# Attention with a paged cache: key pages turned once and kept in DRAM, against keys turned for every batch

## The chip, the core and the metric

The kernel runs on one core of a Trainium2 chip. The metric is the device time of one execution, in microseconds (us). Of the engines, PE is TensorE (matmuls and transposes; PEld its weight loads), DVE is VectorE, ACT is ScalarE, POOL is GpSimd and SP is SyncE, which here only issues transfers. Each engine works through its own list of instructions in order and waits at semaphores.

## What is computed

For 8 batches of 128 rows of 512 numbers the reference computes a layer of attention and, on its result, a linear layer with low-rank experts; both add their input.

```python
q, k, v = x Wq, x Wk, x Wv          # 32 query heads, 8 key/value heads of 128
q, k = rope(rmsnorm(q)), rope(rmsnorm(k))
kc, vc = k_cache[block_table], v_cache[block_table]   # 16 pages of 32 slots for each batch, of 64 pages
scores = q . [kc, k] / sqrt(128)    # 512 cached and 128 new keys, four query heads for each key head
scores = where(valid, scores, -1e30)
x = x + (softmax(scores) . [vc, v]) Wo
x = x + x W + 2 * (two best of 8 experts, gated)
```

The block table gives each batch 16 page numbers between 0 and 63, the same for all eight key heads; the 64 pages of a head are shared by the batches.

## The kernel before

**Order of the work.** A pair g = 8 * head + batch stands for one key head with its four query heads in one batch; there are G = 64, and step s finishes pair s while it prepares s + 1 and s + 2. All engines have their own hand-written list for a step; the order below is fixed by those lists. Precision is kept by splitting every matmul operand into a high part (rounded, written by ACT) and a low part (the rest, written by DVE with `low`, line 860); a product is three passes, high by high, high by low, low by high (`three_passes`, lines 327 to 329).

**PE in a step** (its `step`, line 1426): scores of heads 0 and 1 (line 1389), projection of the queries of s + 2, scores of head 2, values of step s - 1, scores of head 3, transposes of the probabilities of heads 0 to 2 (line 1400), output product Y of s - 1, then `turn_queries(s + 1)` (line 1368), `turn_cached_keys(s + 1)` (line 1375, four transposes of 128 by 128), `turn_new_keys(s + 1)` (line 1342), projection of keys and values of s + 2, transposes of head 3's probabilities and of the probabilities of the new keys (line 1409).

**PSUM.** One bank serves the projected queries "Q", then "T0", "QT" and "T3" in turn: the turned queries and the transposed probabilities of head 3 follow one another there, so the latter wait (`wait_bank`) for `d_qt`, DVE's low part of the turned queries. "KTC" shares a bank with "T1". The scores have two pairs of banks of their own, `ps_s`, and the turned new keys a corner of them.

**ACT at the end of a step:** exponentials and normalisation of head 3, the split of one piece of the next head's weights (`w_split`, line 582), `turned_queries` (666), `cached_keys` (670), `new_keys` (674), head 3's probabilities (690). **DVE there:** the add of Y into y (1076), `qt_lo`, `kt_lo` of the cached and of the new keys, low parts of the probabilities.

**Cached pages.** `kv` holds, for each key head, page and slot, one row of 1 KB: 128 key and 128 value numbers. For pairs 0 to 11 POOL fetches the 512 rows with four indirect gathers (`gather`, `gather_dma`, lines 489 and 497) after its low part of the values, `v_lo` (539, 540). From pair 12 on (`GATHERED`) SP copies them page by page (`cached_pages`, line 427): 16 transfers of 32 rows, the page numbers read into registers. Both write `kv_raw[:, g % 2]`, a buffer of two, with the slots on the partitions; so PE must turn the keys (feature onto the partitions) for every pair.

```python
def cached_pages(g):
    wait(sp, pe_ktc, g - 2)
    wait(sp, p_v, g - 2, 2)
```

**SP in a step:** one piece of the next head's weights and one of the output weights (each once DVE has split the piece two before), the cached pages of s + 2, the split x of s + 4 (`fetch_x`, once the keys of s + 2 are projected).

**The front.** PE runs `WARM` = 14 products on zeros (line 1492), then waits for the first split of x. DVE makes the tables of angles from the constants, with `less_turns` (line 1167) and the splits of the first weights between them; ACT makes sines, their negatives and cosines (lines 615, 620, 626), squares for the norm (661), and splits. The constants arrive in three transfers on ACT's queue (lines 791 to 793).

**The tail.** After the last step come the second layer's products for the batches 2 to 7, with the turn of the last batch's x (`final_turn`, line 1278) inside `second_layer(5)`, then `turn_gated` (1512), `experts_alone` and `lora`.

Of the kernel before, what the change touches and what calls it, by code (L numbers as in the profile page):

```python
# [91 lines left out]
GATHERED = 12  # L92
WARM = 14
# [6 lines left out]
def attention_lora(nc, xT, x, wqkv, wo, kv, normw, kpos, consts, ints, w1, wB, out):  # L100
    with ExitStack() as ctx:
# [14 lines left out]
        kv_raw = sb("kv_raw", [P, 2, CT, 2 * D])  # L116
        y = sb("y", [P, B, HID])
        mask = sb("mask", [P, B, KEYS], BF16)
        cos = sb("cos", [P, B, HALF])
        sin = sb("sin", [P, B, D])  # L120
# [82 lines left out]
        s_ints, s_small, s_ident, s_nw, s_kpos = sem("ints_landed"), sem("small_consts_landed"), sem("identity_landed"), sem("norms_landed"), sem("key_numbers_landed")  # L203
# [9 lines left out]
        s_pages = [sem("pages0_landed"), sem("pages1_landed")]  # L213
# [42 lines left out]
        def wait_kv(eng, g):  # L256

            if g < GATHERED:
                eng.wait_ge(s_kv[g % 2], 16 * CT * (g // 2 + 1))
            else:  # L260
                eng.wait_ge(s_pages[g % 2], 16 * NPP * ((g - GATHERED) // 2 + 1))
# [107 lines left out]
        def _(sp):  # L369
# [45 lines left out]
            def cached_pages(g):  # L415

                wait(sp, pe_ktc, g - 2)
                wait(sp, p_v, g - 2, 2)
                pages = kv.rearrange("(n s) d -> n s d", s=PSIZE)
                for part in range(PPT):  # L420
                    at = slice(part * PSIZE, (part + 1) * PSIZE)
# [27 lines left out]
            for s in range(G):  # L449
                if s == 0:  # L450
                    keep_x(2)
                    keep_x(3)
                    natural_x(0)
                if s + 1 in W_MID:
                    w_load(W_MID[s + 1])
# [15 lines left out]
                if GATHERED <= s + 2 < G:  # L471
                    cached_pages(s + 2)
# [9 lines left out]
        def _(pool):  # L482
# [3 lines left out]
            def gather(g):  # L486

                pool.wait_ge(d_rows, 1)
                nc.gpsimd.tensor_scalar(rows[:, g % B, :], rows[:, g % B, :], float(PAGES * PSIZE), None,
                                        ALU.add).then_inc(p_rows, 1)  # L490

            def gather_dma(g):
                wait(pool, p_rows, g)
                wait(pool, pe_ktc, g - 2)
                wait(pool, p_v, g - 2, 2)
                for t in range(CT):
                    pool.indirect_dma_start(kv_raw[:, g % 2, t, :], None, kv[:, :],
# [62 lines left out]
        def _(act):  # L560
# [170 lines left out]
            def step(s):  # L731
# [15 lines left out]
                if has(g2):  # L747
                    queries(g2)
# [840 lines left out]
```

## Time and profile before

| | |
|---|---|
| median of 3 runs | 1159.44 us (1159.27 to 1160.16) |
| the profiled execution | 1159.95 us |
| its span | 1158.2 us |
| busy share of PE, ACT, DVE, POOL | 99%, 80%, 79%, 48% |
| granted clock of PE over the span | 0.996 of full speed |
| DMA | 87,021 packets, 98.31 MB |

The profile is of one execution; times in it count from the start of its span. An instruction's line of the timeline gives its start, its length, its engine and line, what it writes and reads, and in brackets how long the engine was idle before it and which engine's work ended that. Matmuls overlap, so their starts tell more than their lengths. A group that names line 860 is a split's low part, whatever the operand.

### The profile page before, as it was taken

How to read it: one execution, taken by the hardware profiler on the slowest of the kernel's cores; microseconds unless marked ns; L12 is line 12 of the kernel's file. 1: busy time of each engine (PE TensorE's matmuls, PEld its weight loads, DVE VectorE, ACT ScalarE, POOL GpSimd, SP SyncE). 2: the span in 40 equal slices, each digit the busy share in tenths (PEclk: the TensorE clock that was granted, in tenths of full speed). 3: DMA queues.
4: the chain of work that ended last, by engine and by line, in shares of the span. 5: the costliest groups of instructions: out<-in, count | busy, mean ns of one | idle time of the engine just before them, and what ended most of it. 6: DMA issues, size and time to landing. Idle time of an engine off the chain costs nothing.

```text
span 1158.2 us, 23310 instructions
## 1 busy us (share of the span) xinstructions
PE 1144.2 (99%) x6940; PEld 1031.4 (89%) x6940; DVE 910.0 (79%) x1883; ACT 925.4 (80%) x1833; POOL 551.5 (48%) x573
## 2 busy tenths in 40 slices
PE   7999999999999999999999999999999999999998
PEld 6899988989989998998998999999899899899997
DVE  6988888787778778778778777877877877777756
ACT  5888887888888888888888888888888888887751
POOL 4677766454454444445445445444534544544400
PEclk8999999999999999999999999999999999999999
DMA  6423333232222223233232223322322232321001
GB/s 224 153 92 106 126 95 97 57 88 77 78 87 90 68 87 92 65 88 89 67 88 87 84 73 88 93 63 88 90 67 88 86 80 75 85 82 53 22 2 73
DMA packets 87021, 98.31 MB, mean 85 GB/s; under 512 B 19056, under 2 KB 66032, under 8 KB 86768
## 3 DMA queue, kind: packets, MB, share of 16 engines
q1 hardware_dynamic: 84016, 90.40, 26.2%
q0 software_dynamic: 2304, 6.29, 1.9%
q8 instruction: 57, 0.93, 0.3%
q14 instruction: 68, 0.56, 0.2%
q10 hardware_dynamic: 576, 0.13, 0.1%
HBM read 90.45 MB, written 6.29 MB: 84 GB/s over the span
## 4 chain that ended last, share of the span: by engine, by line
PE 94%; DVE 3%; ACT 1%; issue 1%; DMA 0%; POOL 0%; ACTq 0%; DVEq 0%; POOLq 0%
PE ps_s L1389 19%; PE ps_w L327 19%; PE ps_w L328 19%; PE ps_w L329 19%; PE ps_w L1400 9%; PE ps_w L1368 2%; PE ps_w L1409 2%; PE ps_w L1375 2%; PE ps_s L1308 1%; ACT ps L679 1%; DVE m L936 1%; PE ps_s L1342 1%; DVE ps L960 0%; DVE pt_lo L860 0%; DMA cst<-consts 0%
## 5 line engine op out<-in xcount | busy, mean ns | idle before, releaser
L685 ACT ACTIVATE ps<-ps,recip 128x640 f32<-128x640 f32 x256 | 212.9, 832 | 63.7 <-DVE recip L967 63.4
L860 DVE TENSOR_TENSOR pt_lo<-ps_w,pt_hi 128x512 fp32r<-128x512 f32 x322 | 204.5, 683 | 55.1 <-ACT pt_hi L690 52.5
L679 ACT ACTIVATE ps<-ps,negmax 128x640 f32<-128x640 f32 x256 | 212.8, 831 | 24.0 <-DVE negmax L960 21.8
L960 DVE CUSTOM_DVE_ANT_0 ps<-ps_s,mask 128x640 f32<-128x640 f32 x256 | 209.5, 819 | 6.9 <-PE ps_s L1389 2.4
L507 POOL TENSOR_SCALAR meansq<-sumsq 128x5 f32<-128x5 f32 x63 | 12.4, 197 | 390.7 <-DVE sumsq L927 389.5
L690 ACT ACTIVATE pt_hi<-ps_w 128x512 fp32r<-128x512 f32 x256 | 139.1, 598 | 71.8 <-PE ps_w L1400 70.6
L327 PE MATMUL ps_w<-w_hi,xt_hi 128*128 128x512 f32 (+1 forms) x496 | 173.2, 349 | 3.2 <-DVE w_lo L860 3.2
L328 PE MATMUL ps_w<-w_lo,xt_hi 128*128 128x512 f32 (+1 forms) x496 | 168.5, 340 | 0.0
L329 PE MATMUL ps_w<-w_hi,xt_lo 128*128 128x512 f32 (+1 forms) x496 | 168.3, 339 | 0.0
L1400 PE MATMUL ps_w<-cst,ps 128*128 128x128 f32 x1024 | 133.1, 273 | 0.8 <-DVE qt_lo L860 0.8
L533 POOL TENSOR_TENSOR rot<-rot,m 128x320 f32<-128x320 f32 x126 | 108.4, 882 | 50.5 <-DVE m L936 50.4
L515 POOL TENSOR_TENSOR rot<-u,cos 128x640 f32<-128x640 f32 x63 | 100.2, 1590 | 67.2 <-DVE u L982 67.2
L327 PE MATMUL ps_w<-pt_hi,v_hi 128*128 128x512 f32 x320 | 125.4, 392 | 0.0
L328 PE MATMUL ps_w<-pt_lo,v_hi 128*128 128x512 f32 x320 | 125.2, 391 | 0.0
L329 PE MATMUL ps_w<-pt_hi,v_lo 128*128 128x512 f32 x320 | 124.5, 389 | 0.0
L1389 PE MATMUL ps_s<-kt_hi,qt_hi 128*128 128x320 f32 x512 | 122.0, 319 | 1.7 <-DVE kt_lo L860 1.6
L1400 PEld LDWEIGHTS ps_w<-cst,ps 128*128 128x128 f32 x1024 | 117.2, 141 | 2.0 <-ACT ps L685 1.1
L1389 PE MATMUL ps_s<-kt_hi,qt_lo 128*128 128x320 f32 x512 | 117.2, 310 | 0.0
L1389 PE MATMUL ps_s<-kt_lo,qt_hi 128*128 128x320 f32 x512 | 117.0, 310 | 0.0
L327 PE MATMUL ps_w<-wo_hi,o_hi 128*128 128x512 f32 x256 | 105.4, 412 | 1.0 <-DVE o_lo L860 0.8
L936 DVE TENSOR_TENSOR m<-u,sin 128x640 f32<-128x640 f32 x64 | 105.4, 1647 | 0.3 <-issue 0.3
L327 PEld LDWEIGHTS ps_w<-w_hi,xt_hi 128*128 128x128 f32 x496 | 94.4, 190 | 11.3 <-issue 3.3
(186 smaller groups left out, 2639.6 us busy)
## 6 DMA issues: line engine op xcount, KB each, us to landing
kv_raw<-kv SPq DMA_DIRECT2D x832, 32.0 KB, 1.7
xt_hi<-xsplit SPq DMA_DIRECT2D x56, 256.0 KB
xt_lo<-xsplit SPq DMA_DIRECT2D x56, 256.0 KB
w_raw<-wqkv SPq DMA_DIRECT2D x56, 192.0 KB, 3.4
wo_raw<-wo SPq DMA_DIRECT2D x56, 128.0 KB, 3.3
y<-xT SPq DMA_DIRECT2D x8, 256.0 KB, 3.0
y<-x SPq DMA_DIRECT2D x8, 256.0 KB
out<-y SPq DMA_DIRECT2D x8, 256.0 KB, 2.1
```

Source lines behind the costliest of these rows:

```text
L327: nc.tensor.matmul(out_ap, a_hi, b_hi, start=start and k == 0, stop=False)
L328: nc.tensor.matmul(out_ap, a_hi, b_lo, start=False, stop=False)
L329: last = nc.tensor.matmul(out_ap, a_lo, b_hi, start=False, stop=stop and k == n - 1)
L533: nc.gpsimd.tensor_tensor(rot[:, :, a:a + HALF], rot[:, :, a:a + HALF], m2[:, :, c:c + HALF], ALU.add).then_inc(p_rot, 1)
L679: nc.scalar.activation(ps[:, h, :], ps[:, h, :], ACT.Exp, bias=negmax[:, s % 2, h:h + 1], scale=-1.0, accum_out=rowsum[:, s % 2, h:h + 1]) ...
L685: nc.scalar.activation(ps[:, h, :], ps[:, h, :], ACT.Copy, scale=recip[:, s % 2, h:h + 1]).then_inc(a_norm, 1)
L690: nc.scalar.activation(pt_hi[:, 0:CT, h, :], probs_bank(s, h).rearrange("p (t q) -> p t q", t=CT), ACT.Copy).then_inc(a_pt, 1)
L860: return nc.vector.tensor_tensor(out_ap, full, hi.bitcast(F32), ALU.subtract)
L936: nc.vector.tensor_tensor(m2[:], u[:], sin[:, g % B, :].unsqueeze(1).to_broadcast([P, NH, D]), ALU.mult).then_inc(d_m2, 1)
L960: nc.vector.tensor_tensor_reduce(out=halves(ps[:, h, :]), in0=ps_s[:, h % 2, :, 0:KH], in1=halves(mask[:, s % B, :]), scale=-SCALE, scalar ...
L1389: last = nc.tensor.matmul(ps_s[:, h % 2, half, 0:KH], a, c[:, half * KH:(half + 1) * KH], start=n == 0, stop=n == 2)
L1400: last = nc.tensor.transpose(probs_bank(s, h)[:, t * S:(t + 1) * S], ps[:, h, t * P:(t + 1) * P], ident)
```

## The change

From the third key head on (`KG` = 16, pair 16) the cached keys are turned only once per page. In steps 5 to 52 SP loads 8 pages of the keys of a later head (256 slots, `k_nat`), PE turns them with two transposes into a corner of a scores bank (`turn_natural_keys`), ACT copies the result to `k_turned`, and SP stores it into `kT` in DRAM, 128 features by 32 slots for each page. Eight such portions make a head. For pairs 16 to 63 SP then copies 16 turned pages straight into the key half of `kv_raw` (`key_pages`): 128 partitions of 32 numbers, 128 bytes, each. ACT and DVE split these into `kt_hi` and `kt_lo` from SBUF instead of PSUM, ahead of the turned queries; ACT's `w_split` goes behind. PE's four transposes of the cached keys are left out for these pairs. The values are gathered by POOL for all 64 pairs (from pair 16 on only the value half of a row, 512 bytes); the copies of 1 KB rows by page are gone.

Beside this the front and the tail are others: one transfer of all constants, 24 warm-up products, another order of DVE's table and splits, squares ahead of the sines, no table of negative sines (the rotation subtracts instead), three splits moved (`split_x(2)`, `split_x(s + 3)`, `first_wo_split(3)`); the last turn of x stands behind the first `turn_gated`, and the last base product is cut in two around the second.

```diff
-GATHERED = 12
-WARM = 14
+TURNED = 2
+KG = TURNED * B
+TPAGES = PAGES // B
+TT = TPAGES * PSIZE // P
+AHEAD = 3
+WARM = 24
...
-    if g < GATHERED:
-        eng.wait_ge(s_kv[g % 2], 16 * CT * (g // 2 + 1))
+    eng.wait_ge(s_kv[g % 2], 64 * (g // 2 + 1))
+    eng.wait_ge(s_keys[g % 2], 16 * NPP * ((g - KG) // 2 + 1))
+    eng.wait_ge(s_kstored[h % 2], 16 * (B * ((h - TURNED) // 2) + tiles))
+def naturals(s):
+    n = s + AHEAD
+    return n if KG - B <= n < (HK - 1) * B else None
+def naturals_bank():
+    return ps_s[:, 1, 0, 0:TT * P]
...
-    def cached_pages(g):
-        wait(sp, pe_ktc, g - 2)
-        wait(sp, p_v, g - 2, 2)
+    def natural_keys(s):
+        n = naturals(s)
+        if n > KG - B:
+            sp.wait_ge(pe_nat, n - (KG - B))
+        row = (n + B) * TPAGES * PSIZE
+        sp.dma_start(k_nat[:], kv[row:row + TT * P, 0:D].rearrange("(t p) d -> p t d", t=TT)).then_inc(s_knat, 16)
...
+    def keep_keys(s):
+        sp.wait_ge(a_nat, n - (KG - B) + 1)
+        page = (n + B) * TPAGES
+        sp.dma_start(kT[page:page + TPAGES].rearrange("n d s -> d n s"), k_turned[:]).then_inc(s_kstored[(n // B + 1) % 2], 16)
...
+    def key_pages(g):
+        wait_stored(sp, g // B, B)
+        wait(sp, d_ktc, g - 2)
         for part in range(PPT):
-            at = slice(part * PSIZE, (part + 1) * PSIZE)
...
             for t in range(CT):
-                sp.dma_start(kv_raw[at, g % 2, t, :], pages[bass.ds(ids[t] + g // B * PAGES, 1)].rearrange("o s d -> (o s) d")
-                             ).then_inc(s_pages[g % 2], 16)
+                sp.dma_start(kv_raw[:, g % 2, t, part * PSIZE:(part + 1) * PSIZE],
+                             kT[bass.ds(ids[t] + g // B * PAGES, 1)].rearrange("o d s -> (o d) s")
+                             ).then_inc(s_keys[g % 2], 16)
...
+        if s > 0:
+            keep_keys(s - 1)
+        natural_keys(s)
-        if GATHERED <= s + 2 < G:
-            cached_pages(s + 2)
+        if KG <= s + 2 < G:
+            key_pages(s + 2)
...
-        nc.gpsimd.tensor_scalar(rows[:, g % B, :], rows[:, g % B, :], float(PAGES * PSIZE), None,
-                                ALU.add).then_inc(p_rows, 1)
+        per_row = 2 if g >= KG else 1
+        if KG <= g < KG + B:
+            nc.gpsimd.tensor_scalar(rows[:, g % B, :], rows[:, g % B, :], 2.0, float(per_row * PAGES * PSIZE + 1),
...
-        wait(pool, pe_ktc, g - 2)
+        if g < KG:
+            wait(pool, pe_ktc, g - 2)
         wait(pool, p_v, g - 2, 2)
         for t in range(CT):
-            pool.indirect_dma_start(kv_raw[:, g % 2, t, :], None, kv[:, :],
-                                    bass.IndirectOffsetOnAxis(rows[:, g % B, t:t + 1], 0)
-                                    ).then_inc(s_kv[g % 2], 16)
...
+            else:
+                pool.indirect_dma_start(kv_raw[:, g % 2, t, D:2 * D], None, halves_of_rows,
+                                        bass.IndirectOffsetOnAxis(rows[:, g % B, t:t + 1], 0)
-            if s + 2 < GATHERED:
+            if has(s + 2):
                 gather(s + 2)
                 gather_dma(s + 2)
...
-        nc.scalar.activation(sin[:, :, 0:HALF], ang, ACT.Sin).then_inc(a_sincos, 1)
+        nc.scalar.activation(sin[:], ang, ACT.Sin).then_inc(a_sincos, 1)
...
     def cached_keys(g):
-        wait(act, pe_ktc, g)
-        nc.scalar.activation(kt_hi[:, 0:L], bank("KTC"), ACT.Copy).then_inc(a_ktc, 1)
+        if g < KG:
+            wait(act, pe_ktc, g)
+            nc.scalar.activation(kt_hi[:, 0:L], bank("KTC"), ACT.Copy).then_inc(a_ktc, 1)
+        else:
+            wait_keys(act, g)
+            wait(act, pe_s, g - 1, 4)
+            nc.scalar.activation(tiles_of(kt_hi[:, 0:L]), key_cols(g), ACT.Copy).then_inc(a_ktc, 1)
+    def natural_keys(s):
...
+        act.wait_ge(pe_nat, n - (KG - B) + 1)
+        if n > KG - B:
+            wait_stored(act, (n - 1) // B + 1, (n - 1) % B + 1)
+        nc.scalar.activation(k_turned[:].rearrange("p n s -> p (n s)"), naturals_bank(), ACT.Copy).then_inc(a_nat, 1)
...
+        if s == 1:
+            first_wo_split(3)
...
         if has(s):
+            if HB <= s + 3 < B:
+                split_x(s + 3)
             exps(s, 2)
             norm(s, 2)
...
-        if s == 1:
-            first_wo_split(3)
...
             norm(s, 3)
-        for n in W_AT.get(s, ()):
-            w_split(n)
+        if KG <= g1 < G:
+            cached_keys(g1)
+        else:
+            for n in W_AT.get(s, ()):
+                w_split(n)
         if has(g1):
             turned_queries(g1)
-            cached_keys(g1)
+            if g1 < KG:
+                cached_keys(g1)
             new_keys(g1)
-        if HB <= s + 3 < B:
-            split_x(s + 3)
+        natural_keys(s)
+        if KG <= g1 < G:
+            for n in W_AT.get(s, ()):
+                w_split(n)
         for unit in ("QT", "KTC", "KTN"):
             turn_x(s, unit)
         if has(s):
...
-    act.dma_start(cst[:, C_EXPERT:C_END], consts[:, C_EXPERT:C_END]).then_inc(s_small, 16)
-    act.dma_start(cst[:, 0:C_IDENT], consts[:, 0:C_IDENT]).then_inc(s_small, 16)
-    act.dma_start(ident, consts[:, C_IDENT:C_EXPERT]).then_inc(s_ident, 16)
+    act.dma_start(cst[:], consts[:, :]).then_inc(s_cst, 16)
...
     queries(0)
+    squares(0)
     sines()
-    squares(0)
-    minus_sines()
     cosines()
...
     def cached_keys(g):
         wait(dve, a_ktc, g)
-        low(kt_lo[:, 0:L], bank("KTC"), kt_hi[:, 0:L]).then_inc(d_ktc, 1)
+        if g < KG:
+            low(kt_lo[:, 0:L], bank("KTC"), kt_hi[:, 0:L]).then_inc(d_ktc, 1)
+        else:
+            low(tiles_of(kt_lo[:, 0:L]), key_cols(g), tiles_of(kt_hi[:, 0:L])).then_inc(d_ktc, 1)
...
         over_sum(0, 0)
-        split_x(2)
         rowmax(0, 2)
...
             normed(g1)
+        if s == 1:
+            first_wo_split(3)
         if has(s):
             over_sum(s, 2)
...
-        if s == 1:
-            first_wo_split(3)
...
             nc.vector.tensor_tensor(yb, bank("Y"), yb, ALU.add).then_inc(d_y, 1)
+        if KG <= g1 < G:
+            cached_keys(g1)
         if has(g1):
             turned_queries(g1)
-            cached_keys(g1)
+            if g1 < KG:
+                cached_keys(g1)
             new_keys(g1)
...
-    dve.wait_ge(s_small, 32)
+    dve.wait_ge(s_cst, 16)
...
+    split_x(0)
     tab(nc.vector.tensor_scalar(whole, ang, float(1.0 / TWO_PI), None, ALU.mult))
+    first_kv_low(0)
     tab(nc.vector.tensor_copy(turns, whole))
-    split_x(0)
+    first_kv_low(1)
+    first_w_low(0)
+    first_w_low(1)
     less_turns(TWO_PI_A)
-    first_kv_low(0)
+    first_w_low(2)
+    first_w_low(3)
+    split_x(1)
     less_turns(TWO_PI_B)
-    first_kv_low(1)
-    for k in range(KC):
-        first_w_low(k)
-    split_x(1)
...
     new_keys(0)
+    sums_of_squares(1)
+    split_x(2)
     dve.wait_ge(s_kpos, 16)
     masks(0, 1)
-    sums_of_squares(1)
...
-            if b == HB + 1 and k == KC // 2:
-                final_turn(B - 1, (d_pt, 5 * G))
...
+    def turn_natural_keys(s):
+        n = naturals(s)
+        if n is None:
+            return
+        pe.wait_ge(s_knat, 16 * (n - (KG - B) + 1))
+        wait(pe, d_max, s, 4)
+        for t in range(TT):
+            last = nc.tensor.transpose(naturals_bank()[:, t * P:(t + 1) * P], k_nat[:, t, :], ident)
+        last.then_inc(pe_nat, 1)
     def scores(s, h):
+        if h == 1 and s > 0 and naturals(s - 1) is not None:
+            pe.wait_ge(a_nat, naturals(s - 1) - (KG - B) + 1)
...
         if has(g1):
             turn_queries(g1)
-            turn_cached_keys(g1)
+            if g1 < KG:
+                turn_cached_keys(g1)
             turn_new_keys(g1)
+        turn_natural_keys(s)
...
     second_layer(5)
+    pe.wait_ge(d_y, G)
     turn_gated(0)
+    final_turn(B - 1, (d_pt, 5 * G))
     experts_alone(6)
     experts_alone(7)
     for b in range(HB):
         lora(b)
     three_passes(result_bank(6), x_tiles(6, 0, HID), stop=False)
+    last_base = x_tiles(B - 1, 0, HID)
+    three_passes(result_bank(B - 1), last_base[0:KC // 2], stop=False)
     turn_gated(1)
-    three_passes(result_bank(B - 1), x_tiles(B - 1, 0, HID), stop=False)
+    three_passes(result_bank(B - 1), last_base[KC // 2:KC], start=False, stop=False)
     for b in range(HB, B):
         lora(b)
```

## Rows read from the trace of the kernel before

**Rows 1.** The page, chain that ended last: shares of the span by engine.

```profile
PE 94%; DVE 3%; ACT 1%; issue 1%; DMA 0%; POOL 0%; ACTq 0%; DVEq 0%; POOLq 0%
```

**Rows 2.** Timeline of DVE, ends of two steps: start us, length us, instruction, idle before.

```profile
516.66 0.69 DVE L1076 TENSOR_TENSOR y<-ps_w,y 128x512 f32<-128x512 f32 x1 [1.02 <-PE ps_w L329]
...
533.72 0.69 DVE L1076 TENSOR_TENSOR y<-ps_w,y 128x512 f32<-128x512 f32 x1 [1.02 <-PE ps_w L329]
534.78 0.69 DVE L860 TENSOR_TENSOR qt_lo<-ps_w,qt_hi 128x512 fp32r<-128x512 f32 x1 [0.38 <-ACT qt_hi L666]
535.39 0.68 DVE L860 TENSOR_TENSOR kt_lo<-ps_w,kt_hi 128x512 fp32r<-128x512 f32 x1
```

**Rows 3.** Timeline of PE, the second of these step ends.

```profile
533.95 0.60 PE L1375 MATMUL ps_w<-cst,kv_raw 128*128 128x128 f32 x4
...
534.39 0.27 PE L1342 MATMUL ps_s<-cst,rot 128*128 128x128 f32 x1
...
535.94 0.60 PE L1400 MATMUL ps_w<-cst,ps 128*128 128x128 f32 x4
```

**Rows 4.** Timelines of DVE and PE, end of step 1.

```profile
56.59 0.67 DVE L860 TENSOR_TENSOR qt_lo<-ps_w,qt_hi 128x512 fp32r<-128x512 f32 x1
...
57.98 0.67 DVE L860 TENSOR_TENSOR xt_lo<-y,xt_hi 128x512 fp32r<-128x512 f32 x1
...
57.41 0.63 PE L1400 MATMUL ps_w<-cst,ps 128*128 128x128 f32 x4 [0.33 <-DVE qt_lo L860]
```

**Rows 5.** Timeline of ACT, end of a step in the middle.

```profile
519.52 0.60 ACT L690 ACTIVATE pt_hi<-ps_w 128x512 fp32r<-128x512 f32 x1 [1.17 <-PE ps_w L1400]
...
520.80 0.39 ACT L650 ACTIVATE raw<-ps_w 128x256 f32<-128x256 f32 x1
```

**Rows 6.** Timeline of POOL, last gather of a step and next instruction.

```profile
76.69 0.95 POOL L497 DMA_INDIRECT kv_raw<-kv,rows  x1 [0.30 <-issue]
79.37 0.20 POOL L507 TENSOR_SCALAR meansq<-sumsq 128x5 f32<-128x5 f32 x1 [1.73 <-DVE sumsq L927]
```

**Rows 7.** Timeline of SP, page copies of one step.

```profile
516.99 8.62 SPq L427 DMA_DIRECT2D kv_raw<-kv  x15
```

**Rows 8.** DMA queues, 500 to 517.05 and 1 to 8: packets, MB, share of 16 engines.

```profile
q1 hardware_dynamic: 1344, 1.38, 27.3%
...
q10 hardware_dynamic: 576, 0.13, 8.8%
```

**Rows 9.** ACT's issues of the constants: one issue's time; KB and us from issue to landing.

```profile
1.14 0.45 ACTq L791 DMA_DIRECT2D cst<-consts  x1
...
cst<-consts ACTq DMA_DIRECT2D x1, 64.0 KB, 4.8
```

**Rows 10.** Timeline of DVE, the front.

```profile
5.22 0.24 DVE L1175 TENSOR_SCALAR blkf<-blkf,cst 128x32 f32<-128x32 f32 x1 [1.96 <-DMA cst<-consts]
...
12.57 0.73 DVE L860 TENSOR_TENSOR w_lo<-m,w_hi 128x512 fp32r<-128x512 f32 x1
...
14.27 0.69 DVE L1192 SCALAR_TENSOR_TENSOR ps<-ps 128x512 f32<-128x512 f32 x1
17.54 0.82 DVE L1197 TENSOR_TENSOR u<-raw,nw 128x640 f32<-128x640 f32 x1 [2.58 <-ACT raw L645]
```

**Rows 11.** Timeline of PE, warm-up and first product.

```profile
1.03 5.47 PE L1492 MATMUL ps_s<-top 128*128 128x128 f32 x28 [1.03 <-POOL top L484]
9.66 0.55 PE L327 MATMUL ps_w<-w_hi,xt_hi 128*128 128x256 f32 x1 [3.17 <-DVE w_lo L860]
```

**Rows 12.** Windows: stretch, its length, busy us of PE, PEld, DVE, ACT, POOL, PEclk, DMA share, GB/s.

```profile
9.00:10.00 1.00, 0.34 (x1) 0.37 (x2) 1.00 (x2) 0.92 (x2) 0.69 (x2) 0.50 0.87 289
```

**Rows 13.** Timeline of ACT, first queries after PE's projection.

```profile
16.85 0.60 ACT L645 ACTIVATE raw<-ps_w 128x512 f32<-128x512 f32 x1 [3.87 <-PE ps_w L329]
```

**Rows 14.** Timeline of PE, last experts.

```profile
1141.82 0.33 PE L327 MATMUL ps_s<-w_hi,xt_hi 128*128 128x136 f32 x1 [0.99 <-DVE xt_lo L860]
```

**Rows 15.** DVE's splits of output weights: count; ns min/median/max; first and last start.

```profile
L860 DVE TENSOR_TENSOR wo_lo<-wo_raw,wo_hi x58: 412/418/1480, 114.9 to 1036.3; 128x256 fp32r<-128x256 f32 x58
```

More of the change, by code:

```diff
@@ L116, in attention_lora @@
         kv_raw = sb("kv_raw", [P, 2, CT, 2 * D])
+        k_nat = sb("k_nat", [P, TT, D])
+        k_turned = sb("k_turned", [P, TPAGES, PSIZE])
+        kT = nc.dram_tensor("kT", (HK * PAGES, D, PSIZE), F32).ap()
         y = sb("y", [P, B, HID])
@@ L256, in wait_kv, with wait_keys, wait_stored, key_cols @@
         def wait_kv(eng, g):
-            if g < GATHERED:
-                eng.wait_ge(s_kv[g % 2], 16 * CT * (g // 2 + 1))
-            else:
-                eng.wait_ge(s_pages[g % 2], 16 * NPP * ((g - GATHERED) // 2 + 1))
+            eng.wait_ge(s_kv[g % 2], 64 * (g // 2 + 1))
+        def wait_keys(eng, g):
+            eng.wait_ge(s_keys[g % 2], 16 * NPP * ((g - KG) // 2 + 1))
+        def wait_stored(eng, h, tiles):
+            eng.wait_ge(s_kstored[h % 2], 16 * (B * ((h - TURNED) // 2) + tiles))
+        def naturals(s):
+            n = s + AHEAD
+            return n if KG - B <= n < (HK - 1) * B else None
+        def key_cols(g):
+            return kv_raw[:, g % 2, :, 0:D]
+        def tiles_of(keys):
+            return keys.rearrange("p (t q) -> p t q", t=CT)
+        def naturals_bank():
+            return ps_s[:, 1, 0, 0:TT * P]
         def bank(unit):
@@ L531, in step @@
                     wait(pool, d_m2, g1)
-                    for a, c in ((0, HALF), (HALF, 0)):
+                    for a, c, op in ((0, HALF, ALU.subtract), (HALF, 0, ALU.add)):
                         nc.gpsimd.tensor_tensor(rot[:, :, a:a + HALF], rot[:, :, a:a + HALF],
-                                                m2[:, :, c:c + HALF], ALU.add).then_inc(p_rot, 1)
+                                                m2[:, :, c:c + HALF], op).then_inc(p_rot, 1)
                 if has(s):
@@ L944, in cached_keys @@
                 wait(dve, a_ktc, g)
-                low(kt_lo[:, 0:L], bank("KTC"), kt_hi[:, 0:L]).then_inc(d_ktc, 1)
+                if g < KG:
+                    low(kt_lo[:, 0:L], bank("KTC"), kt_hi[:, 0:L]).then_inc(d_ktc, 1)
+                else:
+                    low(tiles_of(kt_lo[:, 0:L]), key_cols(g), tiles_of(kt_hi[:, 0:L])).then_inc(d_ktc, 1)
             def new_keys(g):
@@ L1207, in _ @@
             dve.wait_ge(d_cos, 1)
-            for a, c in ((0, HALF), (HALF, 0)):
-                nc.vector.tensor_tensor(rot[:, :, a:a + HALF], rot[:, :, a:a + HALF], m2[:, :, c:c + HALF], ALU.add).then_inc(d_rot, 1)
+            for a, c, op in ((0, HALF, ALU.subtract), (HALF, 0, ALU.add)):
+                nc.vector.tensor_tensor(rot[:, :, a:a + HALF], rot[:, :, a:a + HALF], m2[:, :, c:c + HALF], op).then_inc(d_rot, 1)
             dve.wait_ge(d_rot, 2)
```

39 lines of the change are left out of this document (27 added, 12 removed).

## The prediction, on record before the changed kernel was seen

> **What bounds the kernel now.** I read the page first: TensorE (PE) carries 94% of the chain that ended last, DVE 3%, ACT 1% [rows 1]. The view of waits then showed PE's longest wait in the front, 3.17 us, and next to none in the steps. Then the timeline of a step in the middle. The steps repeat: the add into y starts at 516.66 and again at 533.72, so a step lasts 17.06 us and 62 of them make the time [rows 2]. Inside a step PE runs without a hole, so an instruction taken from PE is worth its duration unless what follows it on PE then waits for another engine. For that I read the same stretch on DVE: between the end of the Y product and the transposes of the last probabilities little is left over, as shown below.
>
> The sum is made against the profiled execution: 1159.95 us, span 1158.2 and 1.75 around it. The median of the runs, 1159.44, is 0.5 lower; the forecast is given on that level. About 2.3 us, 0.2%, is what a measurement of this kernel can tell from no change.
>
> **PE's transposes.** The four transposes of a batch's cached keys run from 533.95 to 534.39: 0.44 us, 0.11 each [rows 3]. They go for pairs 16 to 63, in steps 15 to 62: 192 of them. In steps 5 to 52 two come in for the natural pages: 96 at 0.11. So steps 5 to 14 have both (10 x +0.22), steps 15 to 52 lose two (38 x -0.22), steps 53 to 62 lose four (10 x -0.44): 2.2 - 8.4 - 4.4 = -10.6 us of PE.
>
> **What is late next.** The transposes of head 3's probabilities use the PSUM bank of the turned queries, so they wait for DVE's qt_lo. Today qt_lo follows the add into y at once, and the first of these transposes starts at 535.94, 2.22 us after the add (533.72) [rows 2, 3]. For pairs from 16 on the change puts the split of the cached keys between the two. DVE's instructions of this width in a row start 0.61 apart, and the last lasts 0.69 [rows 2]: add, kt_lo, qt_lo are done 0.61 + 0.61 + 0.69 = 1.91 after the add's start. PE follows qt_lo by 0.15 (57.26 to 57.41, where it did wait [rows 4]): 2.06. PE itself would be there at 2.22 - 0.22 = 2.00 in steps 15 to 52 and at 1.78 in steps 53 to 62. It waits 0.06 and 0.28: 38 x 0.06 + 10 x 0.28 = 5.1 us given back. **Steps: -5.5 us.** Bounds: -10.6, if DVE's two instructions come earlier than I think, and 0, if ACT's order delays qt_hi too.
>
> **ACT.** The key split reads SBUF instead of PSUM (same 512 columns) and goes ahead of the queries, in the place of the weight split, which goes behind. New is the copy of 256 turned columns, about the 0.39 us of the raw copy of that width. It lies before the last probabilities, where ACT waits 1.17 us for PE [rows 5]; without that cover 48 x 0.39 = 19 us.
>
> **POOL.** The indirect gathers go on for 52 more pairs, four per step, with one small instruction ahead. Step 3 has them already: the last ends at 77.64 and the engine then waits 1.73 us for the next sums of squares [rows 6]. So this is hidden; what is left of the cover is 1.5 us at the shorter step. Only the values are gathered, so packets halve.
>
> **SP and the DMA queues.** Per step SP issues still 16 page copies, now of 128 partitions x 128 bytes; 15 issues take 8.62 us today [rows 7], 16 make 9.2. Two issues are new (natural pages in, turned pages out); with weights and x some 12 us of the 17. The copies wait for the turned pages' store, done two steps before, and for kt_lo of the pair two before, no longer for POOL's v_lo. Behind them on SP's queue stand the fetches of x, needed more than a step later. The copies land a step ahead of ACT's read of them, which, being in order, would hold up the exponentials of every later head if they were late. Packets per step: 512 of 1 KB go; 2,048 of 128 bytes (key pages), 1,024 of 128 bytes (the store), 256 and 512 of 512 bytes come. In a step of today 1,344 packets take 27.3% of 16 engines for 17.05 us, 55 ns each; on ACT's queue in the front 576 packets, 0.13 MB or 226 bytes on average, took 8.8% of 7 us, 17 ns each [rows 8]. I take 17 ns for the small ones, the row nearest in size: 832 x 55 + 768 x 55 + 3,072 x 17 ns = 140 us of engine time, 8.8 us per engine and step, half of 16.9: nothing on the path. With 55 ns it is 16.1, just under the step. The row speaks for cheap small packets. The Trainium skill speaks against the change here: "DMA: Bandwidth & Descriptors", Specifications, gives 512 bytes as the least transfer for line rate, with a read-modify-write below. By the row the sum stays at -8.0; by that rule, if the read-modify-write takes what the slow rival below assumes, it would be +72. No run so far shows a store of such pieces.
>
> **The front.** DVE's table of angles starts at 5.22, when the constants are there. One load of 101 KB now replaces three; it is the second issue of its queue, at 1.14. The 64 KB piece took 4.8 us from issue to landing [rows 9], nearest in size, so I take 5.94 and start the table at 6.0; the better bound is today's 5.22. PE's first product starts 4.4 us after the table does; two table instructions (the longer kind lasts 0.69 [rows 10]) move from ahead of the split that it needs to behind, about 1.1 us: 9.3 rather than 9.66. More matters the clock: 28 warm-up instructions end at 6.5, PE idles 3.17 us [rows 11], and the granted clock is 0.50, 1.2 GHz, when the first product runs [rows 12]. Ten more warm-up products are 20 instructions; at full speed's 0.11 us they end near 8.7, 0.6 before the work, and the clock should stay up. Then the first query projection ends on DVE's last weight split instead: that is done at 13.30 today [rows 10], with a later table but one table instruction fewer ahead of it at 13.4, and the projection near 14 rather than 16.85 [rows 13]. The next limit is the end of the table on DVE, 14.96 today, 0.8 later: 15.7. The first queries' weighting, now at 17.54 [rows 10], starts there: -1.8, and -0.3 more as the squares go ahead of the sines. **Front: -2.1 us.** Bounds: -2.9 (constants landing as today), and +1.2: no gain, and in step 1, whose end is on the chain in DVE and ACT, two splits like that of 0.60 [rows 5] ahead of an exponential.
>
> **The tail.** The last turn of x moves out of a product and behind the gated transposes, so those, and ACT's and DVE's splits after them, come 0.44 sooner; PE's wait of 0.99 before the last experts [rows 14] shrinks by as much. Half of the last base product stays behind the second gated transposes, 1.4 us, about what the split of those takes. **Tail: -0.4** (-0.9 to +0.3).
>
> **Sum:** -5.5 - 2.1 - 0.4 = -8.0 on 1159.95: 1151.9; on the median's level **1151.4 us**.
>
> **Rivals.**
> *The transposes count in full* (0.20): if DVE is not what PE meets, -10.6 - 2.1 - 0.4: 1146.4. For it: the wait I forecast in steps 15 to 52 is 0.06 us, hardly more than I can read. Against it: 0.28 in the last ten.
> *The front gives nothing* (0.15): the constants land later still or the clock falls all the same, and the delay of step 1 counts: +1.2 instead of -2.1, 1154.7. For it: 0.6 us of idling remain and the load is larger than any in the rows. Against it: DVE's order alone is worth 1.1 us.
> *The step stays as long as it is* (0.10): ACT's longer way at the step's end, or kt_lo later than the turned queries allow, eats the transposes, and the early steps' 2.2 us go against the front: 1159.
> *Small packets bind the DMA engines* (0.08, slower): place: steps 14 to 52, the store and the page copies; it decides from (16.9 x 16 - 88) / 3,072 = 59 ns a packet, as the other traffic takes 88 us. At 70 ns a step is 18.9 us: 38 x 1.9 = 72 us more, 1230. Against it the 17 ns; for it only that no row has 128 bytes alone.
> *DVE's key split blocks against POOL* (0.05, slower): it has two SBUF operands now. One such split with 418 ns typical once took 1,480 [rows 15]; 1.06 us more in each of 48 steps is +51 on the forecast: near 1202. It decides from 8.0 / 48 = 0.17 us a step. Against it: beside POOL's gathers such a split took its usual 0.67 [rows 4]. The Trainium skill, "SBUF — State Buffer", "SBUF: two separate sides", makes this an exclusive lock: a DVE instruction with two SBUF inputs and a GpSimd one that reads SBUF shut each other out, and whichever starts second waits for the whole of the first. The row of 1,480 agrees.
>
> **How the numbers follow.** My forecast has 0.42. Faster by over 0.2%: 0.42 + 0.20 + 0.15 = 0.77; within: 0.10; slower: 0.13. The range leaves out the two slow rivals and little else: from 1145.0 (1146.4 with front and tail at their better bounds) to 1159.5.
>
> **What would show it.** Right: steps near 16.9 us from step 15 on, 17.28 in steps 5 to 14; PE waiting for qt_lo, some 0.06 us a step and 0.28 from step 53 on; ACT not waiting for page copies; granted clock 1.00 from the first product. Wrong: ACT idle before the cached keys on a DMA, DMA shares near 1, kt_lo above 0.7 us, steps of 17 us, the first queries weighted no earlier than 17.5 us.

## The result: slower by 1%, and the profile after

The changed kernel takes 1171.0 us (median of 4 runs, 1170.5 to 1174.2) against 1159.8 for the kernel before beside it: a ratio of 1.0099, 95% interval 1.0086 to 1.0111. The forecast was 1151.4 us, with a range up to 1159.5. Its profiled execution spans 1168.8 us.

The chain of the page, which answers to [rows 1], and two rows of PE's waits:

```profile
PE 75%; DVE 10%; ACT 9%; issue 5%; DMA 0%; POOL 0%; ACTq 0%; DVEq 0%; POOLq 0%
```

```profile
PE ps_w L355 <- DVE o_lo L933: 8.7, 20, 0.9
...
PE ps_w L1492 <- DVE qt_lo L933: 1.2, 6, 0.3
```

PE no longer carries the time alone. It waits 20 times for o_lo, DVE's split of the attention output, which the Y product needs; of qt_lo, the only wait that I forecast in the steps, there is little.

The timeline of DVE at the ends of three steps in the middle, which answers to [rows 2]:

```profile
574.47 0.69 DVE L1153 TENSOR_TENSOR y<-ps_w,y 128x512 f32<-128x512 f32 x1 [1.01 <-PE ps_w L357]
575.07 0.68 DVE L933 TENSOR_TENSOR kt_lo<-kv_raw,kt_hi 128x512 fp32r<-128x512 f32 x1
575.67 0.69 DVE L933 TENSOR_TENSOR qt_lo<-ps_w,qt_hi 128x512 fp32r<-128x512 f32 x1
...
591.95 0.69 DVE L1153 TENSOR_TENSOR y<-ps_w,y 128x512 f32<-128x512 f32 x1 [0.57 <-PE ps_w L357]
...
609.09 0.69 DVE L1153 TENSOR_TENSOR y<-ps_w,y 128x512 f32<-128x512 f32 x1 [1.01 <-PE ps_w L357]
```

One step lasts 17.48 us, the next 17.14, in turn. By these adds into y the 1168.8 us divide as follows (means of the intervals between adds; step s is here the interval from the add in step s to the next one; before, the first of the 64 adds is at 55.99, the 63rd at 1113.85):

| stretch | before | after | forecast |
| --- | --- | --- | --- |
| front, to the first add | 55.99 | 51.58 | -2.1 |
| steps 1 and 2, us a step | 16.89 | 17.60 | no change |
| steps 3 to 10 | 17.12 | 17.78 | 17.05, then 17.28 |
| steps 11 to 14 | 17.05 | 17.31 | 17.28 |
| steps 15 to 52 | 17.06 | 17.27 | 16.90 |
| steps 53 to 59 | 17.05 | 16.90 | 16.90 |
| steps 60 to 62 | 17.06 | 17.24 | 16.90 |
| first add to 63rd | 1057.86 | 1072.96 | -5.5 |
| 63rd add to the end | 44.3 | 44.3 | -0.4 |

The front gained 4.4, the tail nothing; the stretch that should have lost 5.5 us grew by 15.1. Only steps 53 to 59 run as forecast.

**Where a step loses it.** One step of the changed kernel, by the timelines of PE, ACT, DVE and POOL:

```profile
577.99 0.46 PE L1481 MATMUL ps_s<-kt_hi,qt_lo 128*128 128x320 f32 x2
...
578.05 0.60 ACT L764 ACTIVATE pt_hi<-ps_w 128x512 fp32r<-128x512 f32 x1 [0.16 <-PE ps_w L1501]
...
577.93 1.45 DVE L933 TENSOR_TENSOR pt_lo<-ps_w,pt_hi 128x512 fp32r<-128x512 f32 x2 [1.37 <-ACT pt_hi L758]
580.28 0.82 DVE L1038 CUSTOM_DVE_ANT_0 ps<-ps_s,mask 128x640 f32<-128x640 f32 x1 [0.91 <-PE ps_s L1481]
...
577.11 0.95 POOL L556 DMA_INDIRECT kv_raw<-kv,rows  x1 [0.30 <-issue]
578.36 0.94 POOL L556 DMA_INDIRECT kv_raw<-kv,rows  x1 [0.30 <-issue]
581.94 0.20 POOL L566 TENSOR_SCALAR meansq<-sumsq 128x5 f32<-128x5 f32 x1 [2.64 <-DVE sumsq L1000]
...
585.92 1.57 POOL L574 TENSOR_TENSOR rot<-u,cos 128x640 f32<-128x640 f32 x1 [0.94 <-DVE u L1060]
...
586.49 1.69 DVE L1009 TENSOR_TENSOR m<-u,sin 128x640 f32<-128x640 f32 x1
588.10 0.68 DVE L933 TENSOR_TENSOR o_lo<-ps_w,o_hi 128x512 fp32r<-128x512 f32 x1
...
588.92 0.47 PE L355 MATMUL ps_w<-wo_hi,o_hi 128*128 128x512 f32 x1 [0.36 <-DVE o_lo L933]
```

PE is through with the first head's scores at 578.45. DVE, free at 579.38, starts their row maximum at 580.28 and waits until then for PE, 1.8 us after the scores' end. POOL's fourth gather lies on that moment, 578.36 to 579.30; the row maximum starts 0.98 after it ends. What ACT hands to DVE inside the same gather is not late: pt_hi ends at 578.65, and the second of DVE's two pt_lo, 0.69 long, ends at 579.38, so it began at once. From the row maximum on DVE's order is a chain (maximum, exponential, reciprocal, three heads of it, the product with the sine, o_lo), so o_lo comes late, and PE stands before the Y product. POOL itself is not late: behind its gathers it waits 2.64 us for DVE's sums.

The same can be read in the kernel before, which I had not done. Its step 7 still gathers, its step 30 does not (PE, DVE, POOL; then PE, DVE):

```profile
144.28 0.46 PE L1389 MATMUL ps_s<-kt_hi,qt_lo 128*128 128x320 f32 x2
...
146.50 0.82 DVE L960 CUSTOM_DVE_ANT_0 ps<-ps_s,mask 128x640 f32<-128x640 f32 x1 [0.98 <-PE ps_s L1389]
...
144.61 0.95 POOL L497 DMA_INDIRECT kv_raw<-kv,rows  x1 [0.30 <-issue]
...
537.40 0.46 PE L1389 MATMUL ps_s<-kt_hi,qt_lo 128*128 128x320 f32 x2
...
538.41 0.81 DVE L960 CUSTOM_DVE_ANT_0 ps<-ps_s,mask 128x640 f32<-128x640 f32 x1
```

Scores' end to row maximum: 1.76 us beside a gather, 0.55 without. I call this the delay. Before, it is 0.56 in every step from 11 to 62 and 0.56 to 1.76 in steps 1 to 10 (in step 9, at 1.65, DVE is busy with other work of its own; the run with gathers for four pairs alone, below, has 1.62 there too). After, it averages 1.66 in steps 3 to 14 and 1.18 in steps 15 to 52, where it is 0.55 to 0.7 in about half of the steps and 1.7 to 2.1 in most of the others. A delay of about 1 us costs nothing: after 1.08 in step 5 of the kernel before and 1.01 in step 15 of the changed one the adds come at 17.05 and 17.26, as without a gather.

### The profile page after: what moved, and what is told of

It reads as the page before. It is cut to its first block, busy times and chain, and to the rows that moved or that the text cites. A ratio compares the mean times of both kernels' runs of the same rounds, so it can differ in the third digit from the quotient of the medians.

```text
span 1168.8 us, 23543 instructions
## 1 busy us (share of the span) xinstructions
PE 1146.9 (98%) x6864; PEld 1020.7 (87%) x6864; DVE 908.3 (78%) x1883; ACT 932.3 (80%) x1880; POOL 767.1 (66%) x833
## 3 DMA queue, kind: packets, MB, share of 16 engines
q1 hardware_dynamic: 217648, 88.30, 28.5%
## 4 chain that ended last, share of the span: by engine, by line
PE 75%; DVE 10%; ACT 9%; issue 5%; DMA 0%; POOL 0%; ACTq 0%; DVEq 0%; POOLq 0%
PE ps_s L1481 17%; PE ps_w L355 14%; PE ps_w L356 14%; PE ps_w L357 14%; PE ps_w L1492 7%; ACT ps L747 5%; DVE m L1009 3%; PE ps_w L1501 2%; PE ps_w L1448 2%; ACT ps L753 2%; DVE o_lo L933 1%; PE ps_s L1389 1%; DVE pt_lo L933 1%; ACT raw L699 1%; DVE recip L1045 1%
## 5 line engine op out<-in xcount | busy, mean ns | idle before, releaser
L556 POOL DMA_INDIRECT kv_raw<-kv,rows x192 | 189.1, 985 | 70.1 <-issue 47.4
```

Of the source, the lines that this page charges most:

```text
L556: pool.indirect_dma_start(kv_raw[:, g % 2, t, D:2 * D], None, halves_of_rows, bass.IndirectOffsetOnAxis(rows[:, g % B, t:t + 1], 0)).then_ ...
```

## The experiments

Theory G: POOL's gathers make what PE finished known late to DVE and ACT. Rivals: S, the small packets of 128 bytes load the DMA engines; O, the new order of the splits on ACT and DVE; P, POOL is occupied, and what it computes comes late.

**No gathers of values, and gathers everywhere.**

```
-                    if has(s + 2):
+                    if s + 2 < KG:
                         gather(s + 2)
                         gather_dma(s + 2)
```

> The changed kernel, but from pair 16 on POOL gathers no values; the split of the values works on what the buffer still holds (so the cached values of heads 2 to 7 are left out). In the changed kernel the first row maximum of a step starts 1.0 to 2.1 us after the scores are through on PE, where the kernel before has 0.56 in every step without a gather, and PE then waits for o_lo. Theory G (while POOL prepares gathers, what PE finished reaches DVE and ACT late): the delay is gone from step 15 on, the row maximum is back at 0.56, steps last 16.90 instead of 17.28, total 1171 - 38 x 0.38 = 1156 to 1157. Rival S (the packets of 128 bytes load the DMA engines) and rival O (the order of the key split and of ACT's work): 1171, steps unchanged. Rival P (POOL is occupied for 5 us a step, so the norm weights and the turned queries come late): also near 1156; the fourth run tells it from G.

Measured: 1155.15 us, ratio 0.9954 (0.9937 to 0.9971). The delay is 0.56 in every step from 15 on and the steps last 16.89 us: the forecast's 16.90. Steps 3 to 14, which still gather, stay at 17.7. A step of this kernel, PE and DVE:

```profile
589.75 0.45 PE L1481 MATMUL ps_s<-kt_hi,qt_lo 128*128 128x320 f32 x2
...
589.57 1.29 DVE L933 TENSOR_TENSOR pt_lo<-ps_w,pt_hi 128x512 fp32r<-128x512 f32 x2 [1.25 <-ACT pt_hi L758]
590.77 0.81 DVE L1038 CUSTOM_DVE_ANT_0 ps<-ps_s,mask 128x640 f32<-128x640 f32 x1
```

The other way round, on the kernel before (`GATHERED = 12` becomes 64):

> The kernel before with POOL gathering the pages of all 64 pairs instead of the first 12 (SP copies none); nothing else changed, no packets of 128 bytes. Theory G: the first row maximum is late in all steps, as it is in steps 1 to 10 of the kernel before; those eight steps from 3 to 10 average 17.17 us against 17.05, so 52 x 0.12 = +6, about 1165 us. Rival P: late too, POOL waiting no more for the sums of squares. Rivals S and O: 1159, row maximum at 0.56 from step 11 on.

Measured: 1168.66 us, ratio 1.0069 (1.0053 to 1.0086). The waits of DVE show the delay, in this run and in the kernel before:

```profile
DVE ps L960 <- PE ps_s L1389: 23.4, 31, 0.9
```

```profile
DVE ps L960 <- PE ps_s L1389: 2.4, 5, 1.0
```

Steps 15 to 52 average 17.22 instead of 17.06, the delay 1.07 instead of 0.56. Without any page turned and without a packet of 128 bytes, gathers alone cost 8.7 us. S and O fall as the main cause.

**The packets, and POOL's time.**

```
-                if s > 0:
-                    keep_keys(s - 1)
...
-                if KG <= s + 2 < G:
-                    key_pages(s + 2)
```

> The changed kernel without the store of the turned pages and without the copies by page: the 3,072 packets of 128 bytes a step are gone, SP has 17 issues fewer a step, and the key split works on what the buffer holds (so the cached keys of heads 2 to 7 are left out); the gathers of values stay. Theory G: the first row maximum stays late by 0.4 to 1.0 us in most steps, steps of 17.2 to 17.4, total 1168 to 1171. Rival S: 0.56, steps of 16.90, 1156. Rival O and P: 1171.

Measured: 1168.86 us, ratio 1.0072 (1.0055 to 1.0089); the delay is 1.11 in steps 15 to 52, the steps 17.23. Taking 160,512 packets away (the rows of queue q1 of the changed kernel and of this one) gave 2.1 us, about the 2.3 that a measurement of this kernel can tell from no change:

```profile
q1 hardware_dynamic: 217648, 88.30, 28.5%
```

```profile
q1 hardware_dynamic: 57136, 69.37, 17.6%
```

```
+                    elif has(s + 2):
+                        for t in range(CT):
+                            nc.gpsimd.tensor_tensor(idle_out[:, t, :], quarter[:], mhalf[:], ALU.pow)
```

> As the first run (no gathers of values from pair 16 on), but where the four gathers stood POOL does four powers of 128x5 elements, about 1.2 us each, so that it is occupied as long and moves nothing. Theory G: as the first run, 1156 to 1157, row maximum at 0.56. Rival P: as the changed kernel, near 1171.

Measured: 1157.97 us, ratio 0.9979 (0.9970 to 0.9989), the delay 0.56 from step 15 on, steps of 16.93. POOL, PE and DVE:

```profile
570.12 4.58 POOL L608 TENSOR_TENSOR idle_out<-quarter,mhalf 128x5 f32<-128x5 f32 x4
...
574.68 0.46 PE L1487 MATMUL ps_s<-kt_hi,qt_lo 128*128 128x320 f32 x2
...
575.69 0.81 DVE L1044 CUSTOM_DVE_ANT_0 ps<-ps_s,mask 128x640 f32<-128x640 f32 x1
```

POOL's time by itself is worth at most 2.8 of the 15.9 us between the first run and the changed kernel: P falls. What this run does not show is POOL busy at the handover: the powers start earlier than the gathers did and end at 574.70, 0.44 before the scores (575.14), as in nearly all steps. The run with three gathers in a row, below, has POOL busy there.

**The first steps.**

```
-                    if s + 2 < KG:
+                    if s + 2 < 4:
                         gather(s + 2)
```

> The changed kernel with gathers for the first four pairs alone (what later pairs read of the caches is what the buffer holds, so most cached keys and values of heads 0 and 1 and the cached values of heads 2 to 7 are left out). Without gathers from pair 16 on, the steps from 15 on were 16.89 us but steps 3 to 14 were still 17.7, where those of the kernel before with the same gathers were 17.1. Theory G: these too are gathers, and fall to 17.05 in steps 3 and 4 and to 17.27 (two transposes more) in steps 5 to 14: 12 x 0.45 = 5.4 less than the 1155.15 of that run, 1149 to 1150. Rival O (the order of ACT's and DVE's work in the first steps, natural pages): steps 3 to 14 stay at 17.7, 1155.

Measured: 1149.12 us, ratio 0.9909 (0.9892 to 0.9925). Steps 5 to 14 last 17.26 but for one of 17.50, those from 15 on 16.89. O falls for all of these steps. It is left for the interval between the first two adds, 17.11 us here and 16.56 in the kernel before, where the delay hardly differs (0.90 against 0.82). Of the changed kernel's 1171.0, gathers for pairs 4 to 15 are thus 1155.15 - 1149.12 = 6.0 us and those for pairs 16 to 63 are 15.9.

The front and the tail by themselves (in the changed kernel `TURNED = 8`, and SP's copies of whole pages back from pair 12 on):

> The changed kernel with the keys fetched as before: no head's pages are turned ahead, SP copies whole pages from pair 12 on, POOL gathers 12 pairs; the new front, the new order of splits in the first steps and the new tail stay. It prices these by themselves. The first add into y was 4.4 us earlier in the changed kernel (51.58 against 55.99) and its tail no shorter. If nothing else changes: 1159.6 - 4.4 = 1155.2. Theory G adds that the first steps depend on where the gathers fall: if they are caught more often than before, steps 2 to 10 are 17.3 to 18 and up to 4 us go back: 1155 to 1159. Rival O: steps 2 to 6 are long in the changed kernel because of the moved splits: the same 17.6 here in those steps, none later.

Measured: 1158.38 us, ratio 0.9984 (0.9975 to 0.9994). The first add into y is 5.0 us earlier, at 50.95, but the next three intervals are 17.13, 18.06 and 17.57 where the kernel before has 16.56, 17.22 and 16.79. The delay in steps 3 to 5 is 1.67, 1.66, 1.64 (before: 1.23, 0.82, 1.08). So half of the front's gain, 2.5 of 5.0 us, goes back (by the medians two thirds: 1.7 us are left). In the run before this one, which has the same front and gathers for four pairs alone, the second to fourth intervals are 17.20, 16.81 and 17.20 instead of 18.06, 17.57 and 17.70: these are the gathers, which the earlier work meets at another moment. The first interval, 17.1 in both, is not explained by them.

**Where the gathers stand.** If a row of four is what hurts, the change can be had without it.

```
-                        gather_dma(s + 2)
+                        gather_dma(s + 2, range(CT) if s + 2 < SPLIT else range(2))
...
+                    if g1 >= SPLIT:
+                        gather_dma(g1, (2,))
                     times_cosine(g1)
+                    if g1 >= SPLIT:
+                        gather_dma(g1, (3,))
```

> The changed kernel, all of it, but from pair 16 on POOL issues two of the four gathers of a pair where it did and the other two in the next step, one behind the norm weights and one behind the product with the cosine. In the changed kernel increments of PE were seen on time during the first and second gather of a row of four, and late during the third and fourth (the last by 0.98 us after that gather's end). If that builds up over a row of gathers (theory G, narrower): the row maximum is back at 0.56, steps 16.90 from 15 on unless POOL's turned keys and queries, now about 0.7 us later, hold up PE: 1155 to 1158. If every gather delays PE's increments, or POOL's chain becomes the bound, steps stay near 17.2 to 17.4: 1168 to 1173.

Measured with `SPLIT = KG`: 1177.66 us, ratio 1.0155 (1.0138 to 1.0172): the right cure with a new wait. The delay is 0.56 in every step from 15 on, but the steps last 17.35. POOL and DVE:

```profile
551.15 1.64 POOL L557 DMA_INDIRECT kv_raw<-kv,rows  x1 [0.17 <-issue]
552.82 1.59 POOL L575 TENSOR_TENSOR rot<-u,cos 128x640 f32<-128x640 f32 x1
...
552.48 2.62 DVE L1014 TENSOR_TENSOR m<-u,sin 128x640 f32<-128x640 f32 x1
555.02 0.68 DVE L938 TENSOR_TENSOR o_lo<-ps_w,o_hi 128x512 fp32r<-128x512 f32 x1
```

The gather pushes POOL's product with the cosine (552.82 to 554.41) onto DVE's product with the sine, which takes 2.62 us instead of 1.69, and o_lo is late again. The Trainium skill, "SBUF — State Buffer", "SBUF: two separate sides", tells of an exclusive lock between a DVE instruction with two SBUF inputs and a GpSimd one that reads SBUF, held by the one that starts first. These rows agree that the two do not run at once: DVE's product ends 0.69 behind POOL's here, and so it does in the changed kernel's step (587.49 to 588.18). They do not bear out which of the two waits: by the profile's starts DVE is 0.34 us ahead here, and it is the longer one all the same.

> As the run before it, from pair 3 on. Theory G: steps 3 to 14 shorter as well, 17.1 to 17.4 instead of 17.7 if PE's transposes of the cached keys don't wait for the last of the four gathers, which now starts only some 3 us ahead of them: 1150 to 1154. If they wait: as the run before it, or up to 1 us a step worse in 12 steps.

Measured with `SPLIT = 3`: 1173.95 us, ratio 1.0123 (1.0106 to 1.0140); steps of 17.5 up to 14, 17.35 after: the same wait, in more steps.

The next places the third gather behind the first scores that PE hands over, ahead of the inverse norms, and the fourth behind the product with the cosine:

```
+                    if g1 >= SPLIT:
+                        wait(pool, pe_s, s, 4, 1)
+                        gather_dma(g1, (2,))
                     inverse_norms(g1)
...
                     times_cosine(g1)
+                    if g1 >= SPLIT:
+                        gather_dma(g1, (3,))
                     wait(pool, p_m1, g1 - 1)
```

> The changed kernel, all of it, with the gathers of a pair placed otherwise from pair 3 on: two where they stood, the third once PE's first scores of the next step are seen and ahead of the inverse norms, the fourth behind the product with the cosine, where POOL waits 0.83 us for DVE. The split tried before kept the row maximum at 0.56 us but put a gather ahead of the product with the cosine; DVE's product with the sine then took 2.62 us instead of 1.69 and o_lo came late. Theory G (the delay builds up over a row of more than two gathers): row maximum at 0.56, o_lo in time, steps 17.05 to 17.3 up to 14, 16.90 from 15 on, 1149 to 1153. If a gather anywhere in the step costs as much as it did at the end: 17.2 to 17.4 in all steps, 1165 to 1173.

Measured: 1149.38 us, ratio 0.9910 (0.9893 to 0.9927), with the whole computation. The steps are 17.26 in 5 to 14 (one of 17.50) and 16.89 from 15 on. POOL, PE and DVE:

```profile
546.41 1.57 POOL L557 DMA_INDIRECT kv_raw<-kv,rows  x1 [0.46 <-POOL rows L542]
548.28 0.95 POOL L557 DMA_INDIRECT kv_raw<-kv,rows  x1 [0.30 <-issue]
550.00 0.94 POOL L557 DMA_INDIRECT kv_raw<-kv,rows  x1 [0.77 <-PE ps_s L1487]
...
549.27 0.45 PE L1487 MATMUL ps_s<-kt_hi,qt_lo 128*128 128x320 f32 x2
...
550.29 0.81 DVE L1044 CUSTOM_DVE_ANT_0 ps<-ps_s,mask 128x640 f32<-128x640 f32 x1
```

The scores end at 549.72, after two gathers, and the row maximum starts at 550.29, 0.57 later, inside the third, which POOL starts only once it has seen the scores itself.

> As the first of these runs, but three gathers stand in a row at the end of POOL's step and only the fourth behind the product with the cosine. It asks how the delay builds up. If the third and last of a row delays what falls into it to about 1 us past its end, as the fourth did: row maximum 1.3 to 1.8 in most steps, steps of 17.1 to 17.4. If only a fourth gather does: 0.56 to 0.7, the time of the first of these runs.

Measured: 1150.02 us (two runs), ratio 0.9915 (0.9895 to 0.9934); from step 15 on the delay is 0.56 in most steps and at most 1.06. Here the scores do end inside a gather (PE, POOL's third, DVE):

```profile
549.50 0.46 PE L1484 MATMUL ps_s<-kt_hi,qt_lo 128*128 128x320 f32 x2
...
549.75 0.95 POOL L557 DMA_INDIRECT kv_raw<-kv,rows  x1 [0.30 <-issue]
...
550.52 0.81 DVE L1041 CUSTOM_DVE_ANT_0 ps<-ps_s,mask 128x640 f32<-128x640 f32 x1
```

So they do in 44 of the steps from 16 to 61, and in 42 of these the row maximum starts 0.55 to 0.56 later, without waiting for the gather's end. POOL being busy at the handover is thus not enough, and a third gather in a row costs next to nothing; it is the row of four.

The last one moves the key split, on top of the spread gathers:

```
                     exps(s, 3)
+                    if KG <= g1 < G:
+                        cached_keys(g1)
                     norm(s, 3)
```

with DVE's half ahead of the add into y in the same way.

> As the run before it; in addition the split of the cached keys from pair 16 on stands one place earlier: ACT's half ahead of the last head's normalisation, DVE's ahead of the add into y, where DVE waits some 0.6 us for PE. It tests the other half of the forecast, the 0.06 and 0.28 us a step that PE should lose to qt_lo behind kt_lo. In the run without value gathers the steps were 16.89 from 15 on, where PE alone has 17.05 - 0.22 = 16.83 in steps 15 to 52 and 16.61 in 53 to 61. If the wait for qt_lo is what is left: 16.83 to 16.61, 38 x 0.06 + 9 x 0.28 = 4.8 less than the run before it, 1144 to 1148. If another wait takes its place (o_lo, as ACT's last head comes 0.6 later): no change or some us more.

Measured: 1146.72 us, ratio 0.9892 (0.9875 to 0.9908), the fastest of all here. Steps 15 to 52 last 16.83, what PE alone needs; steps 53 to 59 average 16.76, not 16.61. DVE at the end of a step:

```profile
543.46 0.72 DVE L939 TENSOR_TENSOR kt_lo<-kv_raw,kt_hi 128x512 fp32r<-128x512 f32 x1 [0.31 <-ACT kt_hi L735]
544.16 0.69 DVE L1161 TENSOR_TENSOR y<-ps_w,y 128x512 f32<-128x512 f32 x1
545.23 0.69 DVE L939 TENSOR_TENSOR qt_lo<-ps_w,qt_hi 128x512 fp32r<-128x512 f32 x1 [0.38 <-ACT qt_hi L726]
```

The key split sits where DVE used to wait for PE, and qt_lo starts 1.07 after the add instead of 1.20. What holds the last steps at 16.76 I did not follow up.

## Why the prediction was wrong, point by point

**The step that failed is POOL's**: "The indirect gathers go on for 52 more pairs ... So this is hidden." I asked only whether POOL had the time, and by [rows 6] it had: behind its gathers it still waits 2.64 us for DVE, and with POOL about as long occupied by other work the steps were 16.93. What I didn't ask is what a gather does to the other engines while it runs. The kernel before shows it in its first ten steps, but I took the step from its middle, where nobody gathers [rows 2, 3], and costed a change that carries the work of the first steps into all of them. The change in fact has 52 pairs more of them, and in about half of the steps from 15 on they bring the first row maximum up to 1.5 us later (delays of up to 2.1 against 0.56): 17.27 us a step instead of 16.90 in steps 15 to 52. In the prediction's sum this term stood at nothing; the runs without gathers price it at 15.9 us for pairs 16 to 63 and 6.0 for pairs 4 to 15.

That the kernel before hardly suffers (17.12 in steps 3 to 10 against 17.05) has two reasons that the runs show: its gathers often miss the moment of the scores (delays of 0.56 to 1.08 in five of those eight steps), and o_lo has some slack (its delay of 1.08 costs nothing). The faster front alone removed the first: same gathers, 1.64 to 1.67 in steps 3 to 5.

**The step's other terms were about right.** Without gathers the intervals are 17.26 (forecast 17.28) and 16.89 (16.90), which fits -10.6 for the transposes and 5.1 given back to qt_lo; with the gathers spread, the first to the 63rd add takes 1051.96 us, 5.9 less than before (forecast 5.5). Of the 5.1, moving the key split away from qt_lo gave back 2.7 us (1149.38 to 1146.72); the rest is not shown to be that wait. That the spread kernel, at 1149.38, lies 2.0 below the forecast is the front.

**The front was undersized**: -4.4, not -2.1, beyond the better bound. The single load of 101 KB landed before the three loads of before did: DVE's table starts at 4.28, not at my 6.0 [rows 9, 10].

```profile
4.28 0.24 DVE L1255 TENSOR_SCALAR blkf<-blkf,cst 128x32 f32<-128x32 f32 x1 [1.04 <-DMA cst<-consts]
...
13.90 0.82 DVE L1279 TENSOR_TENSOR u<-raw,nw 128x640 f32<-128x640 f32 x1
```

```profile
1.03 7.05 PE L1586 MATMUL ps_s<-top 128*128 128x128 f32 x48 [1.03 <-POOL top L531]
7.83 0.36 PE L355 MATMUL ps_w<-w_hi,xt_hi 128*128 128x256 f32 x1
```

```profile
9.00:10.00 1.00, 1.00 (x8) 0.91 (x7) 1.00 (x3) 0.77 (x2) 0.87 (x1) 1.00 0.86 320
```

The warm-up runs into the first product with no idle time between, and the granted clock is 1.00, 2.4 GHz, where it was 0.50, 1.2 GHz [rows 11, 12]: that half was right. The first queries are weighted at 13.90 instead of 17.54.

**The tail** was oversized: -0.4 forecast, nothing measured, 44.3 us from the 63rd add to the end in both. PE's wait before the last experts shrank as forecast, from 0.99 to 0.56:

```profile
1152.07 0.33 PE L355 MATMUL ps_s<-w_hi,xt_hi 128*128 128x136 f32 x1 [0.56 <-DVE xt_lo L933]
```

PE is through 0.15 us earlier, counted from the 64th add, and the end comes no earlier.

**The rivals.** Small packets do not bind: all packets of q1 together take 28.5% of 16 engines, 0.285 x 16 x 1168.8 us / 217,648 = 24 ns each, near the 17 ns that I took and far from the 59 that would decide; the 160,512 that were taken away, from the difference of the two rows, took about 13 ns each. The key split doesn't block against POOL:

```profile
L933 DVE TENSOR_TENSOR kt_lo<-kv_raw,kt_hi x48: 679/683/752, 298.8 to 1108.8; 128x512 fp32r<-128x512 f32 x48
```

683 ns typical, 752 at most. Both slow rivals fell. Of the others, the transposes do not count in full (16.89, not 16.83, until the key split was moved), the front gives something, and the step did not stay as it was: it grew. The time was slower by a mechanism that was none of mine.

## What to carry to other kernels

Time that an engine has free says only that its own work fits; before extending an operation to the whole run, find the stretch that has it already and compare the other engines' handovers there with a stretch that hasn't. Indirect gathers on POOL are better spread, two here and one there, than issued four in a row beside the moment at which PE hands over what a chain on DVE starts from. And a gain at the front can go back a few steps later if it moves one engine's work against another's.

## What the hardware showed that I had not expected

What PE finished is seen late beside POOL's fourth gather in a row. In 23 steps of the changed kernel the first head's scores end inside that gather, and in 19 of them the row maximum starts 0.94 to 1.09 us after the gather's end. In the other four, steps 54 and 57 to 59, the delay is only 0.55 to 1.03, though the gathers of 57 and 58 lie just as in the late steps: the place in the row does not decide alone. Shortly before the fourth gather both happen: where the scores end 0.19 ahead of it, in step 16, the delay is 2.08, and where they end 0.20 ahead of it, in step 17, it is 0.56. The bytes do not set the lateness: 0.94 after the gather in step 7 of the kernel before, whose gathers move rows twice as long (1 KB against 512 bytes), 0.98 in the step shown here.

ACT sees PE late too, and beside the third of the four gathers. PE, POOL and ACT in the changed kernel:

```profile
852.75 0.63 PE L1492 MATMUL ps_w<-cst,ps 128*128 128x128 f32 x4
...
853.22 0.95 POOL L556 DMA_INDIRECT kv_raw<-kv,rows  x1 [0.30 <-issue]
...
854.11 0.60 ACT L758 ACTIVATE pt_hi<-ps_w 128x512 fp32r<-128x512 f32 x1 [1.51 <-PE ps_w L1492]
```

The last head's transposes end at 853.38, and ACT's split of them starts 0.73 later; it is 0.72 to 0.86 in seven of the steps from 21 to 47 and 0.04 in nearly every step of the kernel before. What ACT hands to DVE is on time in every step: each of DVE's low parts of the probabilities starts within 0.15 us of ACT's end or of DVE being free. In the runs with rows of two and of three gathers hardly any lateness was seen. What PE's handover waits for inside (a queue, a path that the gathers' descriptors share), and why steps 57 and 58 escape, no run here shows, and it stays open.
